# Cross attention with GpSimd's arithmetic given to VectorE, output banks seeded by ScalarE, and a fused add and row maximum

### What does this kernel compute?

```python
scores = jnp.einsum('bqe,bke->bqk', Q, K) * scale + attention_mask   # 512 x 8192, sums over 1024 features
attn = jax.nn.softmax(scores, axis=-1)
return jnp.einsum('bqk,bke->bqe', attn, V)
...
x = x + _L0_xattn_ref(_layernorm(x, axis=-1), mask_BxSxS2_ff0, ctx_2048, ctx_2048, ...)
```

### What was edited?

GpSimd keeps its DMA issues but computes nothing in the cross attention. The key subtractions (`combine`) move to VectorE, into its list. The kept product is no longer added to three blocks' masks by GpSimd (`offer`): ScalarE copies it into the bank of the next block, where TensorE accumulates on top, so that bank serves both following blocks. The running output is no longer scaled and added by VectorE (`accumulate`): ScalarE copies it out of its banks after each step (`take_rows`) and writes the earlier rows, scaled by alpha, into the banks ahead of a step (`seed_rows`), where TensorE accumulates on top. In `scored` the mask addition and the maximum become one instruction whose start value is the earlier maximum. `b_turned` and `b_p_in` each get a second buffer. The entries of VectorE's and ScalarE's lists are reordered in places.

```diff
...
-        p_in, turned = at("b_p_in", [P, W], F32, "lr"), at("b_turned", [P, W], F32, "lr", 2048)
+        p_in, turned = X["p_in"], at("b_turned", [P, 2, W], F32, "lr")
...
             def store_turned(n):
                 sp.wait_ge(b["turned"], n + 1)
-                sp.dma_start(pt_dram[n % PT_RING], turned[:, :]).then_inc(b["pt_stored"], 16)
+                sp.dma_start(pt_dram[n % PT_RING], turned[:, n % 2, :]).then_inc(b[f"pt_stored{n % 2}"], 16)
 
             def load_turned(n):
-                sp.wait_ge(b["pt_stored"], 16 * (n + 1))
-                if n >= 1:
-                    sp.wait_ge(b["pt_lo"], n)
+                sp.wait_ge(b[f"pt_stored{n % 2}"], 16 * (n // 2 + 1))
+                if n >= 2:
+                    sp.wait_ge(b["pt_lo"], n - 1)
                 for j in range(4):
                     rows = slice(32 * j, 32 * j + 32)
-                    sp.dma_start(p_in[rows, :].rearrange("p (i r) -> p i r", i=4),
+                    sp.dma_start(p_in[rows, n % 2, :].rearrange("p (i r) -> p i r", i=4),
...
-            def combine(which, s_):
...
-                    pool.tensor_tensor(out[:, es, :], in0[:, es, :], in1[:, es, :], ALU.subtract).then_inc(combined, 1)
-
-            def offer(group, s_):
-
-                pool.wait_ge(mask_loaded[group], 16 * ((2 * s_ + 2) if group == 0 else s_ + 1))
-                for t in range(2):
-                    pool.wait_ge(b["copied"], 2 * s_ + t + 1)
-                    pool.tensor_tensor(masks[group][:, t, :], masks[group][:, t, :], first[:, t, :],
-                                       ALU.add).then_inc(b["offered"], 1)
...
             for s_ in range(PAIRS_OF_CHUNKS):
                 n = PER_PAIR * s_
-                combine(2, s_)
-                offer(1, s_)
                 pool.wait_ge(b["turned"], n + 2)
                 load_masks(0, n + 4)
-                offer(0, s_)
-                combine(3, s_)
...
-                            if i in (0, 2) and s_:
-                                pe.wait_ge(b["added"], added_at(s_ - 1, (2 if i == 0 else 6) + t))
+                            if i == 0 and s_:
+                                pe.wait_ge(b["added"], added_at(s_ - 1, 2 + t))
...
-                                              first=i in (0, 2, 5) and h == 0 and e == 0, last=h == 1 and e == 1, onto=i not in (0, 2, 5))(pe)
+                                              first=i in (0, 5) and h == 0 and e == 0, last=h == 1 and e == 1, onto=i not in (0, 5))(pe)
...
-                if n >= 2:
+                if 2 <= n < TB:
                     pe.wait_ge(b["acc_done"], n - 1)
+                if n >= TB:
+                    pe.wait_ge(b["seeded"], n - TB + 1)
...
-                                              first=k == 0, last=k == 3)(pe)
+                                              first=n < TB and k == 0, last=k == 3, onto=n >= TB)(pe)
...
             def copy_first(s_, t):
                 product_done(act, s_, 0, t)
                 if s_:
-                    act.wait_ge(b["offered"], 6 * s_)
-                act.activation(first[:, t, :], score_bank(s_, 0, t), ACT.Copy).then_inc(b["copied"], 1)
+                    act.wait_ge(b["added"], added_at(s_ - 1, 6 + t))
+                act.activation(score_bank(s_, 2, t), score_bank(s_, 0, t), ACT.Copy).then_inc(b["copied"], 1)
+
+            def take_rows(n):
+
+                act.wait_ge(b["pv"], 2 * n + 2)
+                act.activation(resid[:, TILE_OF[n % PER_PAIR], :], O_ps(n), ACT.Copy).then_inc(b["acc_done"], 1)
+
+            def seed_rows(n):
+
+                c = n % PER_PAIR
+                act.wait_ge(b["acc_done"], n - 1)
+                act.activation(O_ps(n), resid[:, TILE_OF[c], :], ACT.Copy, scale=alpha[:, c:c + 1]).then_inc(b["seeded"], 1)
...
             def exps(n):
                 s_, c = divmod(n, PER_PAIR)
                 tile, slot = TILE_OF[c], masks[block_of(c)[0]][:, c % 2, :]
-                act.wait_ge(b["stats"], 3 * (n + 1))
...
                 if s_:
                     values_hi(vh - 1)
                     pt_hi(n - 4)
+                    take_rows(n - 5)
+                    seed_rows(n - 3)
                 keys_hi(j + 2)
...
-                    values_hi(vh)
                     pt_hi(n - 3)
                 keys_hi(j + 4)
+                if s_:
+                    values_hi(vh)
+                    take_rows(n - 4)
+                    seed_rows(n - 2)
...
-                dve.tensor_tensor(slot, score_bank(s_, i, t), slot, ALU.add).then_inc(b["added"], 1)
+                top, top_before = row_max[:, c // TB, tile:tile + 1], row_max[:, 1 - c // TB, tile:tile + 1]
+                dve.tensor_tensor_reduce(slot, score_bank(s_, i, t), slot, 1.0, LEAST if n < TB else top_before, ALU.add, ALU.max,
+                                         top).then_inc(b["added"], 1)
                 dve.wait_ge(b["added"], added_at(s_, c))
                 if n < TB:
-                    dve.tensor_reduce(now, slot, AX.X, ALU.max, negate=True).then_inc(b["stats"], 3)
+                    dve.tensor_scalar(now, top, -1.0, None, ALU.mult).then_inc(b["stats"], 2)
                 else:
-                    row = neg_rowmax[:, n % 2:n % 2 + 1]
-                    dve.tensor_reduce(row, slot, AX.X, ALU.max, negate=True).then_inc(b["stats"], 1)
-                    dve.wait_ge(b["stats"], 3 * n + 1)
-                    dve.tensor_tensor(now, before, row, ALU.min).then_inc(b["stats"], 1)
-                    dve.wait_ge(b["stats"], 3 * n + 2)
+                    dve.tensor_scalar(now, top, -1.0, None, ALU.mult).then_inc(b["stats"], 1)
+                    dve.wait_ge(b["stats"], 2 * n + 1)
                     dve.tensor_tensor(change[:, tile:tile + 1], now, before, ALU.subtract).then_inc(b["stats"], 1)
 
...
-                if n:
-                    dve.wait_ge(b["pt_stored"], 16 * n)
-                dve.transpose(turned[:, :], masks[block_of(c)[0]][:, c % 2, :]).then_inc(b["turned"], 1)
+                if n >= 2:
+                    dve.wait_ge(b[f"pt_stored{n % 2}"], 16 * (n // 2))
+                dve.transpose(turned[:, n % 2, :], masks[block_of(c)[0]][:, c % 2, :]).then_inc(b["turned"], 1)
...
-            def accumulate(n):
-                c = n % PER_PAIR
-                tile = TILE_OF[c]
-                dve.wait_ge(b["pv"], 2 * n + 2)
-                if n < TB:
-                    op = dve.tensor_copy(resid[:, tile, :], O_ps(n))
-                else:
-                    dve.wait_ge(b["acc_done"], n - 1)
-                    op = dve.scalar_tensor_tensor(resid[:, tile, :], resid[:, tile, :], alpha[:, c:c + 1], O_ps(n),
-                                                  ALU.mult, ALU.add)
-                op.then_inc(b["acc_done"], 1)
+            def combine(op, s_):
+
+                x1, x2, y1, y2 = (raw_of(r, s_) for r in ("x1", "x2", "y1", "y2"))
+                split = HALVES_SPLIT + 14 * s_
+                for h in range(2):
+                    es = slice(2 * h, 2 * h + 2)
+                    if op == 5:
+                        dve.wait_ge(split_done, split + h + 1)
+                        loaded(dve, "y1", s_)
...
+                    elif op == 3:
+                        dve.wait_ge(b["prepared"], prepared_keys(s_, 5, h))
+                        loaded(dve, "y2", s_)
+                        out, in0, in1 = y1, y2, y1
...
+                    dve.tensor_tensor(out[:, es, :], in0[:, es, :], in1[:, es, :], ALU.subtract).then_inc(b["prepared"], 1)
...
                     values_lo(vh - 1)
-                    accumulate(n - 5)
                     pt_lo(n - 4)
                 keys_lo(j + 2)
                 keys_lo(j + 3)
+                combine(2, s_)
                 if s_ == 0:
                     queries_lo(0)
                     queries_lo(1)
                 if s_:
-                    accumulate(n - 4)
-                    values_lo(vh)
                     pt_lo(n - 3)
+                keys_lo(j + 4)
                 scored(n)
                 scored(n + 1)
-                keys_lo(j + 4)
+                if s_:
+                    values_lo(vh)
                 turn(n)
...
                 if s_:
-                    accumulate(n - 3)
                     pt_lo(n - 2)
...
                 hold(s_, 1, 0)
                 hold(s_, 1, 1)
+                combine(4, s_)
                 keys_lo(j + 8)
                 keys_lo(j + 9)
                 pt_lo(n)
                 if s_:
-                    accumulate(n - 1)
                     values_lo(vh + 1)
                 scored(n + 2)
                 scored(n + 3)
...
-                accumulate(n + 2)
-
+                    combine(5, s_ + 1)
+                    combine(3, s_ + 1)
+
+            combine(5, 0)
+            combine(3, 0)
             for s_ in range(PAIRS_OF_CHUNKS):
                 pair_of_chunks(s_)
             weights_lo(0)
             values_lo(4 * PAIRS_OF_CHUNKS - 1)
...
```

More of the change, by code:

```diff
@@ L459 @@
 MASKED = -1e30
+LEAST = -3e38
 PAIRS = H // 2
```

(103 more changed lines are left out.)

37 lines of the change are left out of this document (14 added, 23 removed).

### What does the profiler show before the change?

One profiled execution on the slowest core, in us unless ns is written; L12 is line 12 of the kernel. 1 busy time (PEld: TensorE's weight loads), 2 busy tenths in 40 slices (PEclk: granted clock), 3 DMA queues, 4 the chain that ended last, 5 costly groups with the idle time before them and its releaser, 6 DMA issues. The chain is left out here.

```text
span 1479.9 us, 17654 instructions
## 1 busy us (share of the span) xinstructions
PE 1366.7 (92%) x6228; PEld 1105.7 (75%) x6228; DVE 1061.3 (72%) x1408; ACT 596.1 (40%) x1041; POOL 455.2 (31%) x364
## 2 busy tenths in 40 slices
PE   7999697998979989889799898999999999999999
PEld 6788476776868777677577676777777788888887
DVE  6666667787876777868677776767776666777675
ACT  3332333343333343424334333255543335676561
POOL 3006734314334044332441430044433003112123
PEclk9999898999989989999999999999999999999999
DMA  7565254563653735546346344380330345997766
GB/s 252 171 226 172 103 190 138 163 205 116 205 164 120 236 113 165 185 135 201 126 155 209 122 132 145 126 242 1 114 131 17 114 142 188 324 325 260 273 251 213
DMA packets 103031, 254.30 MB, mean 172 GB/s; under 512 B 10096, under 2 KB 56240, under 8 KB 89456
## 3 DMA queue, kind: packets, MB, share of 16 engines
q1 hardware_dynamic: 89280, 194.02, 39.9%
q0 software_dynamic: 10784, 48.93, 9.6%
q10 hardware_dynamic: 2880, 10.22, 1.7%
HBM read 210.67 MB, written 41.42 MB: 170 GB/s over the span
## 5 line engine op out<-in xcount | busy, mean ns | idle before, releaser
L37 PE MATMUL banks<-V_hi,b_PT_hi 128*128 128x512 f32 x512 | 215.0, 420 | 74.1 <-DVE b_PT_lo L1615 73.9
L38 PE MATMUL banks<-V_lo,b_PT_hi 128*128 128x512 f32 x512 | 210.2, 411 | 0.0
L39 PE MATMUL banks<-V_hi,b_PT_lo 128*128 128x512 f32 x512 | 209.8, 410 | 0.0
L37 PEld LDWEIGHTS banks<-V_hi,b_PT_hi 128*128 128x128 f32 x512 | 103.2, 202 | 109.3 <-DVE b_PT_lo L1615 87.7
L2697 DVE TENSOR_TENSOR e_lo<-e_raw,e_hi 128x1024 fp32r<-128x1024 f32 x80 | 96.4, 1242 | 34.0 <-ACT e_hi L2524 33.1
L39 PEld LDWEIGHTS banks<-V_hi,b_PT_lo 128*128 128x128 f32 x512 | 102.4, 200 | 23.3
L38 PEld LDWEIGHTS banks<-V_lo,b_PT_hi 128*128 128x128 f32 x512 | 103.1, 201 | 21.3
L1674 DVE SCALAR_TENSOR_TENSOR resid<-resid,b_alpha,banks 128x1024 f32<-128x1024 f32 x60 | 76.3, 1272 | 55.7 <-PE banks L39 55.7
L1615 DVE TENSOR_TENSOR b_PT_lo<-b_p_in,b_PT_hi 128x512 fp32r<-128x512 f32 x64 | 57.4, 897 | 64.0 <-ACT b_PT_hi L1373 64.0
L37 PE MATMUL banks<-b_k_hi,QT_hi 128*128 128x512 f32 x256 | 100.3, 392 | 3.0 <-DVE b_k_lo L1599 3.0
L1373 ACT ACTIVATE b_PT_hi<-b_p_in 128x512 fp32r<-128x512 f32 x64 | 40.1, 627 | 156.2 <-DMA b_p_in<-pt_dram 155.9
(11 more groups left out here) (359 smaller groups left out, 3431.9 us busy)
## 6 DMA issues: line engine op xcount, KB each, us to landing
b_v_raw<-kv SPq DMA_DIRECT2D x30, 1024.0 KB, 5.6
e_raw<-w_up SPq DMA_DIRECT2D x40, 512.0 KB, 5.0
e_raw<-w_down SPq DMA_DIRECT2D x40, 512.0 KB, 6.3
b_k_raw<-kv SPq DMA_DIRECT2D x19, 1024.0 KB, 5.2
raw<-kv SPq DMA_DIRECT2D x18, 1024.0 KB, 5.2
b_s<-mask POOLq DMA_DIRECT2D x32, 512.0 KB, 5.0
pt_dram<-b_turned SPq DMA_DIRECT2D x64, 256.0 KB, 2.2
b_p_in<-pt_dram SPq DMA_DIRECT2D x256, 64.0 KB, 3.6
```

What stands on the lines that cost most here:

```text
L37: pe.matmul(out, lhs_hi, rhs_hi, start=first, stop=False, skip_group_check=onto)
L38: pe.matmul(out, lhs_hi, rhs_lo, start=False, stop=False, skip_group_check=onto)
L39: return pe.matmul(out, lhs_lo, rhs_hi, start=False, stop=last, skip_group_check=onto)
```

### What were the times without the change?

| | before |
|---|---|
| median of three runs | 1485.35 us (1483.82 to 1485.54) |
| profiled execution, its own time | 1481.66 us |
| its span | 1479.9 us |
| PE busy, of the span | 1366.7 us (92%) |
| DVE busy | 1061.3 us (72%) |
| ACT busy | 596.1 us (40%) |
| POOL busy | 455.2 us (31%) |
| GpSimd `offer` (L884), 48 of 128x512 | 86.3 us, 1818 ns each |
| GpSimd `combine` (L877), its largest group, 26 of 128x1024 | 65.3 us, 2528 ns each |
| `pt_lo` (L1615) on VectorE, 64 | min 676, median 686, max 1783 ns |
| low part of a weight (L2697, outside the change), 128x1024 on VectorE | 1242 ns each |

### Did it help?

New time over old: 0.9375, so faster.

The changed kernel took 1392.2 us (median of four runs, 1390.1 to 1394.3) against 1485.4 us before: ratio 0.9375, 95% interval 0.9358 to 0.9391, or 93 us less.

What follows compares the result with a forecast made beforehand. TensorE was taken to bound the cross attention; 57 us of its 87 us of waits and 10 us of clock would come back, so 1485 less 67 gives 1418 us, 8 times in 10 between 1388 and 1455 us.

Steps and rivals of the forecast that it cites:

- That TensorE sets the end and that waits for the probabilities and the keys are what it loses: Cross attention: TensorE busy 92 of 100 us, losing 70.3 us to probabilities and 16.8 to keys; 30 of 87 stay.
- That the second buffers cut the 70 us wait: Reload of turned probabilities: second buffers let it run a step ahead, acting directly on TensorE's 70 us wait.
- What came back of the clock: TensorE's clock of 0.95 costs some 40 us in all; with fewer pauses a fourth, 10 us, may come back.
- near 30 us lighter: VectorE loses accumulations and maxima, together 118 us, and gets 64 subtractions at 1.39 us, 89 us.
- GpSimd's key subtractions as the longer links: Key subtractions, 2.53 us each on GpSimd before, become shorter links once moved to VectorE.
- ScalarE's 130 us of copies, off the path,: ScalarE gets 124 copies at 1.05 us, about 130 us; share from 37% to about 53%, with slack for each.
- The way to the slower side: ScalarE and TensorE wait on each other, 2.1 us in 60 steps: 126 us added, near 1524 us; chance of slower 0.08.
- The fused instruction at the price of the addition: In VectorE's scores, mask addition and maximum as one instruction cost what the replaced addition did; 60 maxima of 0.69 us go.

### Why was the prediction right?

The main cause of the 93 us is that TensorE no longer waits for the turned probabilities: its wait for their low part fell from 70.3 to 13.4 us, and with the shorter pauses its clock rose. Two parts of the change reach the same waits. Starting from a kernel that had the new order of the lists and the product copied to the next bank, but single buffers and the arithmetic as before (1485.5 us, the time of the kernel before), second buffers for the store and the reload of the probabilities brought 1429.6 us. From the same start, moving the arithmetic (key subtractions from GpSimd to VectorE, output accumulation from VectorE to ScalarE and TensorE, addition and maximum fused) brought 1420.5 us. The gains of 56 and 65 us would sum to 121; both together give 1392.2 us, a gain of 93.

The steps of the prediction, one by one:

- **That TensorE sets the end and that waits for the probabilities and the keys are what it loses** held. Those waits were 87 us and are 24 us. The sum let 30 us of them stay, a gain of 57; the trace has 63.
- **That the second buffers cut the 70 us wait** held, in direction and mechanism: SyncE waited 153.6 us for the low part of the step before, ahead of its reloads, and waits 2.6 us now. Taking the second buffers away again cost 56 us with the arithmetic as before and 28 us with it moved. But the prediction credited the buffers with the wait and gave the moves only 30 us less work for VectorE; the moves by themselves are the larger part when they come first (65 against 56 us).
- **What came back of the clock** was the mis-sized term: 10 us were taken, 24 us were measured. TensorE's busy time fell from 1366.7 to 1342.9 us with the same 6228 matmuls. In the stretch from 360 to 460 us the granted clock (2.4 GHz is its upper level, 1.2 its lower) was 0.95 of full speed with TensorE 92% busy, and is 1.00 at 99%. Over the whole cross attention it was 0.94 and is 0.98. Of the 40 us that the prediction put on the low clock, 24 came back, not a fourth. With 63 for the waits and 24 for the clock the sum is 87 us; the spans differ by 89.
- **VectorE "near 30 us lighter"** was wrong by a factor of four: 1061.3 to 929.5 us busy is 132 us less. Two prices were off. The subtractions were priced at 1.39 us, a mean that GpSimd's work had stretched, and take 1.22, 78 us and not 89. And instructions that stayed shrank too: the splits of values from 98.8 to 68.6 us, of keys from 156.0 to 131.6, of probabilities from 57.4 to 44.1, the running sums from 32.5 to 10.7, together 345 to 255 us. The prediction named neither. That GpSimd's arithmetic stretched them is shown by two runs: with only the key subtractions put back on GpSimd the four groups take 338 us again, and with only the new order of the lists in the kernel before, 348 us. The order only chooses who pays: with it alone the running sums already took 10.7 us and the splits of keys 193.3. Priced by the fastest rows of before (an equal split outside the cross attention at 1.24 us) the stretching could have been read from the profile.
- **GpSimd's key subtractions as the longer links** held in direction: with only them back on GpSimd, TensorE waited 19.5 us for low parts of keys instead of 10.3, and the kernel was 16 us slower. How much of that is their length, and how much that they stop VectorE, was not separated.
- **ScalarE's 130 us of copies, off the path,** held: 132 us were measured, ScalarE is about 60% busy in the cross attention (53% were forecast), and undoing this part alone, with the buffers kept, made the kernel slower, 1401.2 us. The way to the slower side, in which each step would wait for its seed, did not come about: no wait of TensorE for ScalarE's seeds stands in the trace's list.
- **The fused instruction at the price of the addition** was a little low: 751 ns and 83 ns for reading the maximum behind it, against 687 ns; 686 ns of maximum are gone. Its own share of the time was not measured.

So the way was right and the size was low: 1418 us were forecast, 26 us too slow, and both the kept waits and the clock erred to that side. VectorE's relief of 132 us, for which the sum had no term of its own, is in the measured time; that this larger miss shows so little in the total is partly luck, as the moves and the buffers cure the same waits.

What each move is worth with the second buffers in: putting only the 64 key subtractions back on GpSimd cost 16 us (1408.5), putting only the accumulation back on VectorE cost 9 us (1401.2), all three moves undone cost 37 us (1429.6). The 12 us beyond 16 and 9 belong to the fused instruction or to the three together; that was not separated, and neither was the 65 us that the three bring with single buffers. Dropping GpSimd's 48 additions to the masks, 86 us of busy time, together with a new order of the lists, changed nothing with single buffers (1485.5 us, ratio 0.9998, interval 0.9985 to 1.0010), and the new order alone nothing either (ratio 0.9991). With second buffers the additions were not tried. Nor were the two buffers tried one at a time.

A reading of why the two parts overlap, which the waits support and no run tests by itself: the low part of the probabilities is late by the sum of a reload through DRAM and of the place that it gets in two in-order lists. Either a reload that starts a step earlier or shorter lists bring it in time for most steps: with the arithmetic moved and single buffers, SyncE still waited 93.5 us for the low part, but TensorE only 31.7 us. Once TensorE is 99% busy at the full clock, as it now is from 360 to 460 us, the second cure finds little left to cure.

### What carries over to other kernels?

When a loop goes through memory and back to the engine that sets the end, look at what the queue that issues the reload waits for: here 153.6 us of SyncE's waits named a missing second buffer, and two more buffers of 128x512 float32, that one and the one for the store, were worth 56 us. Price a moved instruction and its neighbours by their rows where nothing disturbs them; a mean well above its median in rows of one shape was here the sign of contention that the move ended (1666 against 1218 ns). Two cures of one wait do not add, and neither does a part that is undone last show what it would have brought first: four corners (none, each alone, both) show it with two more runs.

### What did the runs show of the hardware?

VectorE's subtractions of two SBUF tiles were stopped by GpSimd's work, not slowed evenly. The split of a key half, 128x1024, has a median of 1.22 us in every kernel looked at; its longest was 2.3 us before, 6.08 us with the subtractions put back on GpSimd into the changed kernel, and 1.31 us in the changed kernel. GpSimd's own subtractions rose with it, from 2.53 to 2.81 us in the largest group. The longest one stands in the trace with the two GpSimd subtractions that ran inside it (start and length in us; the first line holds two instructions, of 6.08 and 1.22 us):

```profile
415.77 7.22 DVE L1641 TENSOR_TENSOR b_k_lo<-b_k_raw,b_k_hi 128x1024 fp32r<-128x1024 f32 x2
...
415.99 4.77 POOL L889 TENSOR_TENSOR raw<-raw 128x1024 f32<-128x1024 f32 x2
```

The stop is 6.08 less 1.22, or 4.9 us, which is the length of the two GpSimd subtractions, 4.8 us, one right behind the other. The Trainium skill, in SBUF — State Buffer, section "Who interferes with whom", says that a VectorE instruction with two SBUF inputs contends with a GpSimd instruction that reads SBUF, and that the port pair that they share is an exclusive lock. By that rule, the traces agree in kind; here the VectorE instruction had started 0.2 us ahead and was still the one that stopped.

Shorter pauses of TensorE also gave back clock. Between the kernel before and the changed one the idle time of TensorE fell by 65 us and its busy time by another 24 us, with a granted clock of 0.97 over the span before and 0.99 after.

ScalarE wrote 128x1024 float32 from SBUF into PSUM with a scale per row in 1120 ns, and read the same shape out of PSUM in 1014 ns, beside 1047 ns from SBUF to SBUF (the split of a key half into its high part, which has no scale per row).
